# Local attention by blocks of 64 queries: four heads a unit on 64x64 tiles, and a second engine for the normalisation

**Trace summary.** One profiled execution on the slowest core, in us unless ns is written; L12 is line 12 of the kernel. 1 busy time (PEld: TensorE's weight loads), 2 busy tenths in 40 slices (PEclk: granted clock), 3 DMA queues, 4 the chain that ended last, 5 costly groups with the idle time before them and its releaser, 6 DMA issues.

```text
span 841.4 us, 12993 instructions
## 1 busy us (share of the span) xinstructions
PE 673.9 (80%) x4514; PEld 406.8 (48%) x4514; DVE 588.3 (70%) x1285; ACT 520.9 (62%) x1237; POOL 237.2 (28%) x233
## 2 busy tenths in 40 slices
PE   6679976776889889858887887677898695779867
PEld 2322232542556556645554554254656543456545
DVE  7882348368998897577787764998454669874564
ACT  4479977654778777144776673745575475565742
POOL 5030040013889789512000000026231000452300
PEclk9689986888555555656999998969999797699998
DMA  9400000000000000000000000000000000000000
GB/s 296 142 1 1 2 2 0 1 0 1 1 2 1 1 2 1 1 0 1 1 2 1 2 2 0 1 0 1 2 2 1 0 1 1 0 2 1 1 1 25
DMA packets 9059, 10.54 MB, mean 13 GB/s; under 512 B 2746, under 2 KB 7844, under 8 KB 8868
## 3 DMA queue, kind: packets, MB, share of 16 engines
q1 hardware_dynamic: 8996, 9.73, 3.5%
HBM read 9.21 MB, written 0.52 MB: 12 GB/s over the span
## 4 chain that ended last, share of the span: by engine, by line
PE 45%; DVE 33%; ACT 9%; issue 8%; POOL 3%; DMA 0%; DVEq 0%; ACTq 0%; POOLq 0%
PE ps L1398 4%; PE ps L1561 4%; PE ps L1658 4%; DVE s_nmB L1040 3%; PE ps L1548 3%; PE ps L1641 3%; PE ps L1678 2%; DVE s_nmD L1319 2%; PE ps L1820 2%; PE ps L1803 2%; ACT arena L522 2%; PE ps L1839 2%; PE ps L1753 2%; PE ps L1469 2%; PE ps L1784 2%
## 5 line engine op out<-in xcount | busy, mean ns | idle before, releaser
L382 POOL TENSOR_SCALAR arena<-arena,s_rB,s_zpu 128x512 uint8<-128x512 f32 x128 | 115.9, 943 | 42.3 <-DVE s_rB L1013 41.5
L417 POOL TENSOR_TENSOR sq<-sq,s_rsD 128x384 f32<-128x384 f32 (+1 forms) x32 | 35.4, 1105 | 296.0 <-DVE s_rsD L1332 296.0
L560 ACT ACTIVATE arena<-ps,s_nmB 128x512 f32<-128x512 f32 x128 | 86.6, 683 | 31.4 <-DVE s_nmB L1040 30.8
L582 ACT ACTIVATE arena<-ps,s_nmx 128x512 f32<-128x512 f32 (+3 forms) x128 | 60.7, 527 | 49.7 <-DVE s_nmx L1138 49.3
L1040 DVE TENSOR_REDUCE s_nmB<-ps 128x2 f32<-128x1024 f32 x64 | 77.4, 1218 | 6.6 <-PE ps L1548 6.2
L1133 DVE TENSOR_REDUCE s_nmx<-ps 128x1 f32<-128x512 f32 (+3 forms) x128 | 56.6, 484 | 20.5 <-PE ps L1644 20.0
L522 ACT ACTIVATE arena<-ps 128x1024 f32<-128x1024 f32 x64 | 60.9, 1026 | 5.8 <-PE ps L1453 5.8
L1561 PE MATMUL ps<-cst,arena 128*128 128x128 f32 x256 | 61.9, 421 | 1.2 <-ACT arena L552 0.8
L1404 PE MATMUL ps<-ones 128*128 128x512 f16 x134 | 43.5, 488 | 22.2 <-ACT s_wn L493 6.6
L1319 DVE TENSOR_REDUCE s_nmD<-ps 128x2 f32<-128x384 f32 (+1 forms) x64 | 33.5, 524 | 39.1 <-PE ps L1787 28.9
L1561 PEld LDWEIGHTS ps<-cst,arena 128*128 128x128 f32 x256 | 49.3, 221 | 14.4 <-POOL arena L382 7.9
(11 more groups left out here) (344 smaller groups left out, 1562.3 us busy)
## 6 DMA issues: line engine op xcount, KB each, us to landing
vec<-in_vec SPq DMA_DIRECT2D x1, 1882.0 KB, 11.9
w_d<-in_wqkv SPq DMA_DIRECT2D x2, 768.0 KB
vec<-in_vec SPq DMA_DIRECT2D x1, 960.0 KB, 8.3
w_h<-in_w SPq DMA_DIRECT2D x2, 341.0 KB
x_tok<-in_x SPq DMA_DIRECT2D x1, 512.0 KB, 4.1
arena<-in_w_f SPq DMA_DIRECT2D x2, 256.0 KB, 7.9
rope<-in_rope SPq DMA_DIRECT2D x1, 512.0 KB, 10.4
w_do<-in_wo SPq DMA_DIRECT2D x2, 256.0 KB
```

The costliest lines, as they stand in the source:

```text
L382: nc.gpsimd.tensor_scalar(u8[:, n % 4, j // 2, :, 2 * (j % 2)], prob[:, n % 2, j * 512:j * 512 + 512], sm("rB", 8)[:, c:c + 1], sm("zpu", ...
L417: nc.gpsimd.tensor_tensor(pr, pr, per_row(rs, 256 - k0), ALU.mult).then_inc(sem["normD"], 1)
L560: nc.scalar.activation(prob[:, n % 2, j * 512:j * 512 + 512], ps[:, j, :], ACT.Exp, bias=sm("nmB", 8)[:, c:c + 1], accum_out=sm("sumB", 8) ...
L582: nc.scalar.activation(probC[:, n % 2, at(qt):at(qt) + w], ps[:, bank, col:col + w], ACT.Exp, bias=nmx[:, TB * b + qt, h:h + 1]).then_inc( ...
```

**Timings so far.**

| | before |
|---|---|
| median of three runs | 843.0 us (842.24 to 846.91) |
| the profiled execution | 843.34 us, span 841.4 us |
| mean granted TensorE clock in it | 0.813 of full speed |
| busy in the span: TensorE matmul | 673.9 us (80%) |
| VectorE | 588.3 us (70%) |
| ScalarE | 520.9 us (62%) |
| GpSimd | 237.2 us (28%) |

**Computes.**

```python
DH, DHD, WINDOW, DEPTH = 8, 64, 64, 2
...
def local_attention(q, k, v):
    b, h, n, d = q.shape
    w = n // WINDOW
    bq = q.reshape(b, h, w, WINDOW, d) * QK_SCALE
    ...
    bk, bv = (look_around(bk), look_around(bv))      # each block: the block before it and itself
    ...
    sim = jnp.einsum('bhwid,bhwjd->bhwij', bq, bk)
    mask = (i < j) | (i > j + WINDOW) | (j == -1)
    sim = jnp.where(mask, -jnp.finfo(sim.dtype).max, sim)
    attn = jax.nn.softmax(sim, axis=-1)
    out = jnp.einsum('bhwij,bhwjd->bhwid', attn, bv)
```

**Patch.** A unit becomes one tile of 128 queries and four heads, so a batch has 8 units. The two blocks of 64 queries of a tile get their own products: each block has 128 keys (the block before and itself), on a 64x64 part of TensorE's array by head and block. The keys of the first block of a tile are read in swapped order, so that both blocks have the tile's own layout; the mask is written into PSUM first and follows that order. The values of the first block are then 64 rows of the tile before and 64 of the tile, which GpSimd copies together into the place of the queries, two copies a tile. A unit has four transposes of 128x128 in place of eight for the same four heads, and products with the values of 64 columns. The normalisation stays on GpSimd in the first batch and is VectorE's in the second. Two operations of the rotation fall into a unit in place of one.

```diff
+            def mixed_values(l, t):
+                b = t // TB
+                pool.wait_ge(sem["qkT_D"], 8 * (B * l + b) + 4)
+                if T * l + t:
+                    pool.wait_ge(sem["normD"], 2 * (T * l + min(t, TB)))
+                step(nc.gpsimd.tensor_copy(qkvD[0:WINDOW, t, 0:INNER], qkvD[0:WINDOW, t, 2 * INNER:3 * INNER]), "mixD")
+                if t % TB:
+                    step(nc.gpsimd.tensor_copy(qkvD[WINDOW:P, t, 0:INNER], qkvD[WINDOW:P, t - 1, 2 * INNER:3 * INNER]), "mixD")
             for l in range(DEPTH):
-                for u in range(T * 4):
...
+                for b in range(B):
+                    for u in range(TB * 2):
+                        U = T * 2 * l + TB * 2 * b + u
+                        if u % 2 == 0:
+                            mixed_values(l, TB * b + u // 2)
+                        if b:
+                            continue
+                        pool.wait_ge(sem["ratesD"], TB * 2 * l + u + 1)
+                        rs = sm("rsD", 16)[:, 4 * (U % 4):4 * (U % 4) + 4]
+                        nc.gpsimd.tensor_tensor(prob_d(U), prob_d(U), per_row(rs, P), ALU.mult).then_inc(sem["normD"], 1)
...
@@ ScalarE
-                            for j in range(2):
+                            for k in range(4):
+                                j, a = divmod(k, 2)
...
+                                nc.scalar.activation(prob_d(U)[:, k, :], scores_d(u)[:, j, a, :], ACT.Exp,
...
@@ VectorE
+                            step(V.tensor_reduce(nm, scores_d(u), X, ALU.max, negate=True))
...
+                        if b == 0 and u < TB * 2:
+                            next(rest, None)
                         if u >= 1:
...
+                            if b == 0:
+                                free(V.reciprocal(rs, sm("sumD", 16)[:, c:c + 4]), "ratesD")
+                            else:
+                                recip(rs, sm("sumD", 16)[:, c:c + 4])
+                                free(V.tensor_tensor(prob_d(U - 1), prob_d(U - 1), per_row(rs, P), ALU.mult), "normD")
+                        if b == 0 and u < TB * 2:
                             next(rest, None)
...
@@ TensorE
+                def s_d(b, u):
+                    t = TB * b + u // 2
+                    m = P * (u % (2 * TB) < 2)
+                    for j in range(2):
+                        M(ps[:, 6 * (u % 2) + j, 0:256], identb[:, :], dmask[:, m:m + P].unsqueeze(1).to_broadcast([P, 2, P]),
+                          start=True, stop=False)
+                    for a in range(2):
+                        for half in range(2):
+                            for j in range(2):
+                                r, pair = slice(64 * j, 64 * j + 64), 2 * (u % 2) + a
+                                q = qTD[r, pair, t * P + WINDOW * half:t * P + WINDOW * half + WINDOW]
+                                o = scores_d(u)[WINDOW * half:WINDOW * half + WINDOW, j, a, :]
+                                k = kTD[r, pair, t * P:t * P + P]
+                                if half == 0 and t % TB == 0:
+                                    o, k = o[:, 0:WINDOW], k[:, 0:WINDOW]
+                                elif half == 0:
+                                    k = kTD[r, pair, t * P - WINDOW:t * P + WINDOW].rearrange("p (n c) -> p n c", c=WINDOW)[:, ::-1, :]
+                                ins = M(o, q, k, start=False, stop=(a == 1))
+                    ins.then_inc(sem["sD"], 1)
+
+                def pv_d(t, v):
+                    for half in range(2):
+                        rows = slice(0, WINDOW if half == 0 and t % TB == 0 else P)
+                        for a in range(2):
+                            for j in range(2):
+                                pair, c = 2 * (v % 2) + a, P * (2 * j + a) + WINDOW * half
+                                values = 2 * INNER * half + DHD * (2 * pair + j)
+                                o = P * pair + WINDOW * half
+                                ins = M(ps[64 * j:64 * j + 64, 4 + t % 2, o:o + WINDOW], qkvD[rows, t, values:values + DHD],
+                                        probTD[rows, v % 2, c:c + WINDOW], start=True, stop=True)
+                    ins.then_inc(sem["pvD"], 1)
...
-                            for j in range(2):
-                                M(ps[:, 6 * (u % 2) + j, k0:256], qTD[64 * j:64 * j + 64, pair, t * P:(t + 1) * P],
-                                  kTD[64 * j:64 * j + 64, pair, (t - 1) * P + k0:(t + 1) * P], start=True, stop=False)
...
+                            s_d(b, u)
-                        if b == 1 and u < TB:
-                            project_o(u)
...
+                        if b == 1 and u < TB // 2:
+                            project_o(2 * u)
+                            project_o(2 * u + 1)
...
+                            for k in range(4):
+                                ins = nc.tensor.transpose(ps[:, 2 + u % 2, P * k:P * k + P], prob_d(U - 2)[:, k, :], ident)
                             ins.then_inc(sem["ptD"], 1)
                         if u >= 3:
...
+                            pe.wait_ge(sem["mixD"], 2 * (T * l + t) - (B * l + b) + 1)
...
+                            pv_d(t, u - 3)
```

More of the change, by code:

```diff
@@ L280, in prob_d, with scores_d @@
         def prob_d(U):
-            a = (wide["sq"], wide["dev"])[U // 2 % 2][:, 4 * (U % 2):4 * (U % 2) + 4, :]
-            return a.rearrange("p t c -> p (t c)").rearrange("p (j k) -> p j k", j=2)
+            return (wide["sq"], wide["dev"])[U // 2 % 2][:, 4 * (U % 2):4 * (U % 2) + 4, :]
+        def scores_d(u):
+            return ps[:, 6 * (u % 2):6 * (u % 2) + 2, 0:256].rearrange("p j (a k) -> p j a k", k=P)
         def rope_terms(engine, t0, n, i, t1, t2, step):
@@ L409, in _ @@
             again_c(pool, 1, nc.gpsimd.tensor_copy)
-            for l in range(DEPTH):
-                for u in range(T * 4):
[L412 to L417, removed]
+            def mixed_values(l, t):
[6 more added lines that the diff above has]
+                    step(nc.gpsimd.tensor_copy(qkvD[WINDOW:P, t, 0:INNER], qkvD[WINDOW:P, t - 1, 2 * INNER:3 * INNER]), "mixD")
+            for l in range(DEPTH):
+                for b in range(B):
[8 more added lines that the diff above has]
+                        nc.gpsimd.tensor_tensor(prob_d(U), prob_d(U), per_row(rs, P), ALU.mult).then_inc(sem["normD"], 1)
         @block.scalar
@@ L638, in _ @@
                 for b in range(B):
-                    for u in range(TB * 4 + 2):
-                        U = T * 4 * l + TB * 4 * b + u
-                        if u == TB * 4 and b == 0:
+                    for u in range(TB * 2 + 2):
+                        U = T * 2 * l + TB * 2 * b + u
+                        if u == TB * 2 and b == 0:
                             turned_qk(1)
-                        if u < TB * 4:
-                            t, pair = divmod(u, 4)
-                            first = t == 0
+                        if u < TB * 2:
                             act.wait_ge(sem["maxD"], U + 1)
@@ L648, in _ @@
                                 act.wait_ge(sem["ptD"], U - 3)
-                            for j in range(2):
[L650 to L656, removed]
+                            for k in range(4):
+                                j, a = divmod(k, 2)
+                                c = 4 * (U % 4) + k
+                                h = 8 * (TB * b + u // 2) + 4 * (u % 2) + 2 * a + j
+                                nc.scalar.activation(prob_d(U)[:, k, :], scores_d(u)[:, j, a, :], ACT.Exp,
+                                                     scale=sm("dq8", 8 * T)[:, h:h + 1], bias=sm("nbD", 16)[:, c:c + 1],
+                                                     accum_out=sm("sumD", 16)[:, c:c + 1]).then_inc(sem["expD"], 1)
+                        if b == 1 and u == 6:
                             squares_d(0)
@@ L662, in _ @@
                                 act.wait_ge(sem["pvD"], U - 3)
[L663 to L666, removed]
+                            nc.scalar.activation(probTD[:, v % 2, :], ps[:, 2 + v % 2, :], ACT.Copy).then_inc(sem["ptcD"], 1)
                 roots_d(0)
@@ L825, in put_o @@
             def put_o(l, t):
-                dve.wait_ge(sem["pvD"], T * 4 * l + 4 * t + 4)
+                dve.wait_ge(sem["pvD"], T * 2 * l + 2 * t + 2)
                 free(V.tensor_copy(oTD[:, :, t * P:t * P + P], ps[:, 4 + t % 2, :].rearrange("p (a b) -> p a b", b=P)),
@@ L1219, in factors @@
                        d_.rearrange("p (t k h) -> p t k h", t=TB, k=2)[:, :, 0, :], 8.0, ALU.mult, name="d_dn")
-                for a in (wide["sq"], wide["dev"]) if l == 0 else ():
-                    step(V.memset(a[:, :, :].rearrange("p t c -> p (t c)").rearrange("p (n k) -> p n k", k=256)[:, :, 0:WINDOW],
-                                  0.0), "outside")
                 for t in range(TB):
@@ L1304, in _ @@
                 for b in range(B):
-                    for u in range(TB * 4 + 1):
```

(98 more changed lines are left out.)

**After the run.** Run time went down by 3.0%.

The changed kernel takes 818.37 us (median of four runs, 815.84 to 818.45) against 843.31 us for the kernel before (also a median of four): a ratio of 0.9697, with a 95% interval of 0.9662 to 0.9732. The profiled execution has a span of 816.6 us, 24.8 us less than before.

What follows compares the result with a forecast made beforehand. TensorE was taken to bound the second batch and VectorE the first. Savings of 10 us less about 3 in the second and about 4 in the first make 11 us a layer, 22 for two: 821 us, between 805 and 838.

Steps and rivals of the forecast that it cites:

- 7 us a layer in the second batch: Second batch's local attention: eight units save 10 us by shorter TensorE work, and about 3 us is taken back.
- 4 in the first: First batch's attention: of some 0.7 us a unit saved on VectorE, about 4 us a batch arrive at the end.
- the attention's ring of engines: Last two layers' local attention: TensorE's scores, VectorE's maximum, ScalarE's exponential, normalisation, turned probabilities, values, passed round between engines.
- from 4.3 us for four heads to an estimated 3.0: TensorE, second batch, four heads: new work is mask 0.4, scores 1.2, transposes 0.6, values 0.8 us.
- about 3 us for fill, drain and output products: Second batch: longer fill and drain, and output products crowded into two units, take back about 3 of 10 us.
- 1.2 us for sixteen score instructions: TensorE's scores in a four-head unit: 1,024 columns where two rounds had 768, on four tiles that may overlap; 1.2 us.
- 0.8 us for the values: TensorE's products with the values in a four-head unit: half the columns, estimated at 0.8 us.
- The prediction's strongest case for a slower end: Small tiles don't overlap, units cost TensorE 4.3 us, GpSimd adds a first-batch wait: about 850 us; chance of slower 0.09.
- VectorE sets it: First batch: VectorE also carries the rotation, operations of 1.21 us between maxima of 0.56 us, and sets the pace.
- VectorE's part: First batch: one maximum of about 0.70 us replaces two, one pair of small operations less: some 0.7 us a unit.

**Why the prediction was right, and where its terms were off.**

The forecast was 821 us in a range of 805 to 838; 818.4 us was measured, from 843.3. The prediction added up 7 us a layer in the second batch and 4 in the first. Measured in the first layer were 7.0 and 7.4, less 1.65 us in the turning of queries and keys between them, for which it had no term.

**The main cause.** The attention of the two layers became 26.1 us shorter (170.4 to 144.3 us), and that has two parts: units of four heads, which halve the rounds of the attention's ring of engines, and TensorE's shorter work within them. With four heads a unit and TensorE's work brought back to the old amount (3.68 us for four heads, 3.64 before) by repeating masks, transposes and value products, the attention took 159.3 us: the larger units are worth 11.1 us and the shorter work, added to them, 15.0. (In the total, that kernel took 830.1 us against 844.5, which is 14.4 us; the rest of its span was 4.3 us shorter than before, though the change takes only 0.5 us of work from it, so the total credits the larger units with too much.) The shorter work alone did not pay: with the small tiles, the mixed values and the split normalisation kept, but two heads a unit, the kernel took 849.5 us against 844.4 before, at a lower clock. The split of the normalisation is no part of the gain that can be told: with all of it on GpSimd beside the copies 815.9 us were measured, with all of it on VectorE 815.7, and these intervals overlap the changed kernel's.

**The second batch.** The prediction put its saving, 7 us a layer, down to TensorE, from 4.3 us for four heads to an estimated 3.0, less about 3 us for fill, drain and output products. The size was right, 37.78 us to 30.78, and TensorE's shorter work does carry most of it: with the old amount of work in four-head units the batch took 35.54 us at the same clock as before. But the term was mis-sized, and that the net came out is in part luck. TensorE's work went from 3.64 to 2.13 us, and the round of four heads only from 4.28 to 3.34 us, in which TensorE waits about 1 us for ScalarE's copy of the turned probabilities, which stands behind exponentials of a later unit in ScalarE's order. Also, the 4.3 us were not all TensorE's work: about 0.65 us were waits for GpSimd's normalisation and ScalarE's copies. With the old amount of work in four-head units TensorE ran through this batch with no wait for another engine, and the 2.2 us that were gained there come from that. The prediction had no term for waits that fall away with fewer rounds. With TensorE's work at 3.24 us for four heads the batch took 32.89 us.

**Instructions on small tiles.** The prediction reckoned 1.2 us for sixteen score instructions and 0.8 us for the values. They took 0.60 and 0.62 us. A score instruction of 128 columns was spaced 37 ns, where one of the output products, 128 columns on the whole array, takes 120 ns (32 in 3.84 us). TensorEngine Tiling (Array Packing) in the Trainium skill says, under Tiling Modes, that different tiles can load weights and multiply in parallel; the trace agrees, with three of the small instructions in the time of one large. The prediction's strongest case for a slower end, that the small tiles would not overlap, is thereby out.

**The first batch.** The prediction said that VectorE sets it and that about 4 us would arrive; 7.4 did (39.69 to 32.28 us). VectorE's part was right: 4.35 us less busy time, 45 instructions for 69, one maximum of 0.69 us for two of 0.56. The rest of the gain is idle time of VectorE: 7.8 us of the stage before, 4.8 after. With TensorE's old amount of work in four-head units the batch took 34.57 us: VectorE's busy time stayed low at 27.30 us, and its idle time was 7.3 us again. So 5.1 of the 7.4 us go with the larger units, and 4.6 us less of VectorE's busy time with them; the rest goes with TensorE's shorter work, as less idle time of VectorE, which the prediction left out. When the normalisation of this batch was moved to VectorE as well, 4.6 us more of its time, the batch grew only from 32.3 to 34.1 us: VectorE is the fullest engine there, but it doesn't set the batch alone.

**What the prediction left out: the clock.** Less TensorE work came with a lower granted clock: in the first layer 0.67 in the first batch where it was 0.87, 0.89 in the second where it was 1.00. In the first batch TensorE idled 2.05 us for the exponentials and 3.63 us for the first normalisation, and then ran at 1.2 GHz from 566.87 to about 582 us. What this cost the batch no run separates; VectorE stood idle there for 1.35 and 0.85 us until scores at that clock had ended. After it the cost can be read. The 32 products that turn queries and keys took 4.94 us instead of 3.55, most of the 1.65 us that this stage lost. And the same program of the second batch took 28.17 us at a clock of 1.00, in the kernel with all of the normalisation on VectorE, against 30.78 at 0.89. In the two-head kernel the second batch was only 0.6 us ahead of the kernel before when its clock fell, as its waits had grown, and its rounds then took 2.21 us at 1.2 GHz against 1.97 before.

**What stays open.** What two-head units would have gained with the clock held up isn't settled: doubling TensorE's work there kept the clock at 1.00 in the second batch only, cost 3.82 us for four heads and took 856.7 us. Nor was it tried whether two-head units lose by VectorE's normalisation in the second batch, for which TensorE waited 1.30 us at once. The division of the 26.1 us, 11.1 for the larger units and 15.0 for the shorter work within them, holds for adding them in this order, and the second part includes what the lower clock cost. Why the rest of the span took up to 6 us less in the kernels with repeated work than in the changed kernel, with the same code, was not looked into.

**What to carry to other kernels.**

Where engines pass small units round a ring, count for one round the work of the fullest engine and the waits beside it: a larger unit removes waits, a shorter operation only the work, and here the second paid only together with the first. Before booking a saving on TensorE, look for the next engine in the round (here 3.3 us with TensorE at 2.13) and for what the clock may do when TensorE has less to do. Repeating an operation with the same result is a cheap test of whether its time matters, but read it by the edited stages: here a total that rose by 3 us hid 8 us in them.

**What was not expected of the hardware.**

In the run that did masks, transposes and value products twice in four-head units, the second set of transposes and of value products cost 0.45 and 0.46 us a unit, less than the 0.58 and 0.62 us of the first set in the changed kernel. What in the first set takes the difference was not tried.

GpSimd's multiplication of 128x512 by the reciprocals took 1.93 us beside VectorE's rotation and 1.04 us alone, and its copy of 64x512 1.57 and 0.60 us; the same multiplication on VectorE took 0.69 us. In the changed kernel's first batch:

```profile
568.46 1.93 POOL L433 TENSOR_TENSOR sq<-sq,s_rsD 128x512 f32<-128x512 f32 x1 [1.65 <-DVE s_rsD L1338]
570.52 1.57 POOL L420 COPY arena<-arena 64x512 f32<-64x512 f32 x1
...
581.49 1.36 POOL L433 TENSOR_TENSOR sq<-sq,s_rsD 128x512 f32<-128x512 f32 x1
...
588.41 0.60 POOL L420 COPY arena<-arena 64x512 f32<-64x512 f32 x1
...
589.76 1.04 POOL L433 TENSOR_TENSOR dev<-dev,s_rsD 128x512 f32<-128x512 f32 x1
```

The GPSIMD Engine Reference of the Trainium skill, under Specifications, names the shared interfaces to SBUF and contention with VectorE's operations on two SBUF inputs; the trace agrees, the rotation's operations having two such inputs. VectorE was touched too: the rotation step of 128x512 at 581.99 us took 1.41 us while GpSimd multiplied, and the same step took 0.69 us with GpSimd idle (561.85 us).
